# A new order of all stages, and rows of the gate written sorted by remainder

## The chip, the cores and the metric

The kernel runs on the 8 cores of one Trainium2 chip, each core with the same program and its own share of the data: four cores for each of the two sequences, each with one quarter of the final rows. The metric is the time of one execution on the device in microseconds, that of the slowest core. The engines of a core are TensorE (PE; its weight loads are PEld), VectorE (DVE), ScalarE (ACT), GpSimd (POOL) and SyncE (SP), which issues most DMAs.

## What is computed

Four layers follow one another on x of shape (2, 2048, 128), each `x = x + layer(layernorm(x))`. Cut to what matters:

```python
# 1: Mamba2 and an MLP (heads 4 x 64, state 64)
zxbcdt = u @ W_in                             # z (256), xBC (384), dt (4)
xBC = silu(causal_conv4(xBC) + conv_b)        # x_s (256), B (64), C (64)
h[t] = exp(dt*A) * h[t-1] + dt*x_s[t] B[t]    # state; the scan
y = h C + D * x_s
h = u + rmsnorm(y * silu(z), norm_w) @ W_out  # the gate
x = x + h + silu(rmsnorm(h, rms_w) @ w1 + b1) @ w2 + b2
# 2 and 4: rows and weight quantised in blocks of 32 to fp6, then x @ W.T + bias
# 3: a long convolution along the sequence: irfft(rfft(x) * rfft(filter)), filter from an MLP
```

## The kernel before

A core computes its whole sequence of 2048 rows up to the third layer, and the last steps for its own quarter. The sequence is cut into 4 blocks of 512 rows, 8 pairs of 256 and 16 chunks of 128. A row t of a block is 4q + s; the remainder s (four classes, S = 4) is what the stages behind the gate are sorted by, because block tokens lie on the partitions as 4 rows per partition.

The scan runs chunk by chunk. For a pair j TensorE projects x, z and B, C (`project`, `project_z`, `project_bc`, called x.j, z.j, bc.j below), VectorE runs the convolution of x (`conv`), ScalarE takes the silus (`silu_x`, `silu_z`, `silu_bc`), TensorE turns x (`x_turn`), ScalarE copies it (`take_xn`, xn.j) and GpSimd weighs it (`inputs`, in.j). For a chunk c TensorE makes `products` (prod.c), VectorE scans the decays (`decays`), weighs (`weigh`) and scales C (`decayed_c`, cte.c), TensorE computes `state` and `scan`, ScalarE decays the state (`decayed_state`, hd.c), VectorE adds it (`carry`, line 834) and adds D x_s to the output (`collect`, line 844), and then multiplies by silu(z) into GB (`gate`, line 857). The gate reads YT and ZT in the order of the rows, with a step of 4 elements, and writes GB sorted by remainder, in runs of 32.

After the four chunks of a block i, TensorE sums squares (`rows_ss`, ss.i) and projects (`rows_out`, rowsout.i); VectorE, GpSimd and ScalarE normalise (`gate_norm`, `gate_root` = groot.i, `h_rows`, `mean_squares` = ms.i, `h_norm`, `h_root` = hroot.i, `make_hn`); TensorE turns the rows (`hn_turn`) and runs the MLP (`up`, `down`), ScalarE its silus; VectorE adds (`mlp_out`). Then come the quantising (VectorE `quants` and `quantised` = qA.i and qB.i, GpSimd `quantised` = quant.i), its turn (`q_turn`), the product (`ffn`, `ffn_out`) and the block's part of the convolution (`block_dft`, `convolve`, `select`). The filter's transform is made beside the first chunks (`filter_first` = f1, `filter_second` = f2, `filter_bias` = fbias, `filter_dft` = fdft, `filter_spectrum` = fspec, `filter_quad`). The decays of the first 4 chunks (group 0) and of the other 12 (group 1) are made by `step_sums`, `decay_sums` (decsums), `decay_turn`, `take_rows` and others; SP stores ROWS to DRAM and reads the rows back, broadcast to all partitions. Behind the reads for group 0 SP issues the late loads of the MLP's and the quantiser's parameters, for which `weights`, `quantised_weight` and `add_bias` (bias.i) wait.

The order on each engine is written out by a planner's tables. All engines loop over slots t; a stage with number s in the table of its engine is issued at slot s (chunks repeat every 8 slots, pairs every 16), and stages of one slot go in the order of the loop's lines. The numbers order stages within an engine only; a semaphore holds an instruction until what it reads is there and what it overwrites has been read. No engine passes a waiting instruction.

Of the kernel before, what the change touches and what calls it, by code (L numbers as in the profile page):

```python
# [63 lines left out]
def build(nc, x, w_in, conv_w, conv_b, dt_bias, a_log, d_param, norm_w, w_out, rms_w, mlp_w1, mlp_b1,  # L64
          mlp_w2, mlp_b2, f_w1, f_b1, f_w2, f_b2, q_w, q_b, masks, dft, idft, pos, pick, out):
    ctx = ExitStack()
    with ctx:
# [282 lines left out]
        POOL_MLP = (65, 95, 143, 176)  # L350
        POOL_LN3 = (108, 146, 187, 219)
        POOL_FFN = (67, 123, 154, 194)
        POOL_ROOT2 = (88, 142, 169, 198)
# [1560 lines left out]
```

## Time and profile before

| | |
|---|---|
| median of 3 runs | 243.48 us (243.3 to 245.88) |
| profiled execution | 241.64 us |
| its span, slowest core (core 2) | 239.7 us |
| spans of the cores | 234.6 to 239.7 us |
| PE busy | 200.8 us, 84% of the span |
| DVE busy | 188.2 us, 78% |
| ACT busy | 131.8 us, 55% |
| POOL busy | 100.9 us, 42% |

A busy share is an average over stages. Times in the rows below are microseconds from the start of the span of core 2; the mean of one instruction is in nanoseconds. A matmul in fp32 shows as two instructions in the trace. A row of the timeline gives the start, the length, the engine, the line of the kernel, the operation, what it writes and reads, the count of instructions merged into the row and, in brackets, how long the engine stood idle before it and what released it.

### The profile page before, as it was taken

Reading aid. Unit: us, or ns where it says so; the run is one execution under the profiler, and the core shown is the slowest. Engines: PE = TensorE matmul, PEld = TensorE weight load, DVE = VectorE, ACT = ScalarE, POOL = GpSimd, SP = SyncE. Lnnn points to the kernel's source line nnn. Section 1 sums busy time; section 2 is a strip of 40 time slices with the busy share of each in tenths; the row PEclk is TensorE's granted clock in tenths of the full one; section 3 lists DMA queues with packets and bytes.
Section 4 is the critical chain, followed back from the end, with each engine's and each line's share of the span. In section 5 each row is a group of like instructions: output and inputs, shape, how many; then the busy total and the mean of one; then the engine's idle time right before and its main releaser. Section 6 shows DMA issues by size and latency. Waiting matters only on the chain.

```text
span 239.7 us, 4285 instructions; the slowest of 8 cores (234.6 to 239.7 us)
## 1 busy us (share of the span) xinstructions
PE 200.8 (84%) x1335; PEld 162.9 (68%) x1335; DVE 188.2 (78%) x525; ACT 131.8 (55%) x385; POOL 100.9 (42%) x122
## 2 busy tenths in 40 slices
PE   0547879989898998699979999969987959978983
PEld 0424558568875785587856769848975859877883
DVE  2229562999899999637799998996884988799992
ACT  2025768798518562595649658656785637230031
POOL 6020330270497459692342974076247044200051
PEclk9999998899999999799979999985995886888887
DMA  4790496000059823112005400200000000000001
GB/s 129 188 220 12 122 144 144 0 0 3 8 167 124 108 55 80 32 35 52 16 1 84 51 0 4 87 1 0 3 1 0 3 1 0 0 3 0 0 1 44
DMA packets 13462, 11.53 MB, mean 48 GB/s; under 512 B 3712, under 2 KB 10048, under 8 KB 13376
## 3 DMA queue, kind: packets, MB, share of 16 engines
q1 hardware_dynamic: 12256, 11.19, 22.8%
q10 hardware_dynamic: 1184, 0.08, 0.4%
q8 instruction: 10, 0.16, 0.3%
...
## 4 chain that ended last, share of the span: by engine, by line
PE 29%; DVE 26%; issue 16%; POOL 12%; ACT 8%; DMA 6%; SPq 1%; DVEq 0%; POOLq 0%; ACTq 0%
DMA FW<-in_L_attn_b_W_dram 6%; PE bank L1757 4%; DVE XC L743 3%; PE bank L1569 3%; PE bank L1717 3%; PE bank L1704 3%; PE bank L1740 3%; POOL WX L498 2%; PE bank L1502 2%; DVE ES L807 2%; DVE FILT L1001 1%; PE bank L1727 1%; DVE YT L844 1%; PE bank L1558 1%; DVE GB L857 1%
## 5 line engine op out<-in xcount | busy, mean ns | idle before, releaser
L1757 PE MATMUL bank<-MK 128*128 128x128 f32 x162 | 24.4, 320 | 5.0 <-DVE reg L895 2.7
L1757 PEld LDWEIGHTS bank<-MK 128*128 128x128 f32 x162 | 23.0, 230 | 6.3 <-DVE reg L895 2.9
L743 DVE SCALAR_TENSOR_TENSOR XC<-XR,CW,XC 128x256 f32<-128x256 f32 x48 | 23.0, 544 | 4.4 <-ACT XC L1166 4.4
L498 POOL TENSOR_TENSOR WX<-XN,DWT 128x512 f32<-128x512 f32 x8 | 12.6, 1581 | 31.4 <-ACT XN L1202 23.9
L807 DVE TENSOR_TENSOR_SCAN ES<-rows,MK 128x512 f32<-128x512 f32 x16 | 22.0, 1377 | 0.1
L1248 ACT ACTIVATE reg<-bank,B 128x256 f32<-128x256 f32 x32 | 14.2, 474 | 11.2 <-PE bank L1704 11.0
L1569 PE MATMUL bank<-UT,WBC 128*128 128x256 f32 x64 | 18.2, 435 | 0.0
L1704 PE MATMUL bank<-reg,W 128*128 128x256 f32 x64 | 18.1, 439 | 0.2
L1704 PEld LDWEIGHTS bank<-reg,W 128*128 128x128 f32 x64 | 13.7, 228 | 4.0 <-ACT reg L1248 0.5
L1569 PEld LDWEIGHTS bank<-UT,WBC 128*128 128x128 f32 x64 | 13.7, 221 | 3.1 <-issue 1.0
L1717 PEld LDWEIGHTS bank<-W,reg 128*128 128x128 f32 x128 | 15.3, 196 | 0.2
L1717 PE MATMUL bank<-W,reg 128*128 128x128 f32 x128 | 15.3, 279 | 0.0
...
L1656 PE MATMUL bank<-CTE,HS 64*64 64x128 f32 x128 | 14.2, 299 | 0.0
L1653 PE MATMUL bank<-MT,XDT 128*64 128x128 f32 x128 | 13.7, 292 | 0.3
L953 DVE SCALAR_TENSOR_TENSOR X<-bank,rs,reg 128x128 f32<-128x128 f32 x20 | 5.9, 346 | 9.6 <-PE bank L1740 9.5
L826 DVE TENSOR_TENSOR MT<-ES,bank 128x512 f32<-128x512 f32 x16 | 10.9, 679 | 2.5 <-ACT BN L1209 2.5
L1558 PE MATMUL bank<-UT,WI 128*128 128x256 f32 x32 | 12.3, 523 | 0.6 <-ACT XN L1202 0.6
L857 DVE TENSOR_TENSOR GB<-YT,ZT 128x256 f32<-128x256 f32 x16 | 12.4, 776 | 0.0
L521 POOL TENSOR_TENSOR rgate<-gvar,NEGH 128x4 f32<-128x4 f32 x4 | 4.4, 1093 | 16.1 <-DVE gvar L865 16.1
L1502 PE MATMUL bank<-reg,FW 128*128 128x512 f32 x8 | 6.2, 866 | 5.3 <-DMA FW<-in_L_attn_b_W_dram 3.2
L1512 PE MATMUL bank<-MK,UN 128*128 128x128 f32 x16 | 2.9, 313 | 9.0 <-DVE UN L702 8.1
(199 smaller groups left out, 544.2 us busy)
## 6 DMA issues: line engine op xcount, KB each, us to landing
...
```

The source lines that it names most:

```text
L498: pool.tensor_tensor(flat(WX[:, u]), flat(XN[:, u]), wide(DWT, j), ALU.mult).then_inc(wx_ready, 1)
L743: ins = dve.scalar_tensor_tensor(out=dst, in0=XR[:, u, m, k:k + PT], scalar=CW[:, m, k:k + 1], in1=dst, op0=ALU.mult, op1=ALU.add)
L807: dve.tensor_tensor_scan(ES[:, :, :].rearrange("p h t -> p (h t)"), DAR[:, c % 4, :], IDENT4, 0.0, ALU.mult, ALU.add).then_inc(es_ready, 1)
L857: dve.tensor_tensor(GB[:, i % 2, :, :, k * P // S:(k + 1) * P // S], by_class(YT[:, c % 2]), by_class(ZT[:, c // 2 % 4, :, c % 2 * P:(c % ...
L1248: act.activation(H1T[:, u, f], UP_B[(FM * u + f) % 3], ACT.Silu, bias=B1[:, f:f + 1]).then_inc(h1_ready, 1)
L1558: mm = pe.matmul(X_B[:, m * PT:(m + 1) * PT], WI[:, DIN + m * P:DIN + (m + 1) * P], UT[:, cols], start=True, stop=True)
L1569: mm = pe.matmul(BC_B, WBC[:, k, :], UT[:, j * PT + k:(j + 1) * PT + k], start=(k == 0), stop=(k == TAPS - 1))
L1653: pe.matmul(y_of(hh), XDT[:, j % 2, e, hh, :], MT[:, c % 3, hh, :], start=True, stop=False)
L1656: mm = pe.matmul(y_of(hh), HS[n, c % 2, hh // 2], CTE[n, c % 2, hh // 2], start=False, stop=True)
L1704: pe.matmul(UP_B[k % 3], W1[:, f * P:(f + 1) * P], HNT[:, u], start=True, stop=True).then_inc(up_psum, 1)
L1717: mm = pe.matmul(OUT_B[:, s * D:(s + 1) * D], H1T[:, u, f, o:o + P], W2[:, f, :], start=(f == 0), stop=(f == FM - 1))
L1757: pe.matmul(bank[7][:, 0:P], IDENT, IDENT, start=True, stop=True)
```

## The change

Two things. First, the tables of all five engines' loops get new numbers, so that nearly every stage has a new slot. What moves past what, on each engine, is in the tables of the diff. Second, the rows are sorted by remainder one step earlier: `silu_z` reads its bank in order and writes ZT sorted, a step of 64 elements from one element to the next; `collect` reads in order and writes YT sorted, with a step of 32 elements; `gate` then reads both in runs of 32 elements without a stride and writes GB as before.

```diff
-        PE_SUMS = (-4, 12, 16)
-        PE_SUMS0 = (-62, -36, -33)
-        PE_X = -40
-        PE_F1 = (-38, -6, 3, -23)
-        PE_FILTER = (14, 18, 19, 20, 29, 30, 33, 49)
+        PE_SUMS = (-4, 1, 9)
+        PE_SUMS0 = (-45, -24, -21)
+        PE_X = -39
+        PE_F1 = (-22, -8, -6, -17)
+        PE_FILTER = (13, 19, 20, 22, 25, 26, 26, 47)
...
-        PE_DFT1 = (117, 150, 193, 227)
-        PE_SS = (45, 70, 111, 138)
-        PE_TURN = (55, 89, 126, 154)
-        PE_QUANT = (83, 120, 162, 197)
-        PE_ROWS = (45, 69, 110, 138)
+        PE_DFT1 = (122, 152, 208, 227)
+        PE_SS = (39, 69, 110, 147)
+        PE_TURN = (55, 88, 135, 159)
+        PE_QUANT = (84, 122, 159, 197)
+        PE_ROWS = (37, 70, 115, 147)
...
-        ACT_SQ = 18
-        ACT_RAW = -37
-        ACT_SZ = -10
-        ACT_GROUP0 = (-46, -33, -25)
-        ACT_GROUP = (-2, 14, 21)
+        ACT_SQ = 15
+        ACT_RAW = -39
+        ACT_SZ = -13
+        ACT_GROUP0 = (-40, -25, -22)
+        ACT_GROUP = (-2, 3, 9)
...
-        DVE_CTE = -7
-        DVE_GATED = 8
-        DVE_FB = (10, 12, 15, 23)
-        DVE_WEIGHTS = (19, 17)
-        DVE_FFN = (101, 130, 156, 199)
-        DVE_SELECT = (106, 146, 184, 216)
-        DVE_GATE = (43, 71, 114, 136)
-        DVE_HROWS = (47, 75, 116, 139)
-        DVE_QB = (70, 113, 150, 195)
-        DVE_NORM = (52, 81, 121, 148)
+        DVE_CTE = -10
+        DVE_GATED = 6
+        DVE_FB = (8, 10, 11, 16)
+        DVE_WEIGHTS = (0, 14)
+        DVE_FFN = (99, 121, 166, 198)
+        DVE_SELECT = (105, 126, 178, 225)
+        DVE_GATE = (42, 74, 114, 142)
+        DVE_HROWS = (44, 77, 115, 145)
+        DVE_QB = (71, 113, 162, 194)
+        DVE_NORM = (48, 81, 118, 164)
...
-        POOL_VF = (33, 37, 48, 66)
-        POOL_GATE = (43, 73, 122, 159)
-        POOL_NORM = (52, 87, 141, 159)
-        POOL_QUANT = (81, 125, 165, 197)
-        DVE_VF = (23, 23, 45, 53)
+        POOL_VF = (27, 28, 45, 70)
+        POOL_GATE = (37, 75, 117, 149)
+        POOL_NORM = (53, 84, 129, 158)
+        POOL_QUANT = (75, 126, 159, 194)
+        DVE_VF = (18, 21, 36, 53)
...
                 for m in range(M):
-                    ins = dve.scalar_tensor_tensor(out=YT[:, u, m], in0=XC[:, j % 4, m, e * P:(e + 1) * P],
-                                                   scalar=DPC[:, m:m + 1], in1=YA_B[:, m * P:(m + 1) * P],
+                    in_order = lambda row: row.rearrange("p (q s) -> p q s", s=S)
+                    ins = dve.scalar_tensor_tensor(out=YT[:, u, m].rearrange("p (s q) -> p q s", s=S),
+                                                   in0=in_order(XC[:, j % 4, m, e * P:(e + 1) * P]),
+                                                   scalar=DPC[:, m:m + 1], in1=in_order(YA_B[:, m * P:(m + 1) * P]),
                                                    op0=ALU.mult, op1=ALU.add)
...
-                by_class = lambda rows: rows.rearrange("p m (q s) -> p m s q", s=S)
-                dve.tensor_tensor(GB[:, i % 2, :, :, k * P // S:(k + 1) * P // S], by_class(YT[:, c % 2]),
-                                  by_class(ZT[:, c // 2 % 4, :, c % 2 * P:(c % 2 + 1) * P]), ALU.mult).then_inc(gate_ready, 1)
+                dve.tensor_tensor(GB[:, i % 2, :, :, k * P // S:(k + 1) * P // S], YT[:, c % 2].rearrange("p m (s q) -> p m s q", s=S),
+                                  ZT[:, c // 2 % 4].rearrange("p m (s q) -> p m s q", s=S)[:, :, :, c % 2 * P // S:(c % 2 + 1) * P // S],
+                                  ALU.mult).then_inc(gate_ready, 1)
...
-                act.activation(ZT[:, j % 4], Z_B[:, :].rearrange("p (m t) -> p m t", t=PT), ACT.Silu)\
+                act.activation(ZT[:, j % 4].rearrange("p m (s q) -> p m q s", s=S),
+                               Z_B[:, :].rearrange("p (m q s) -> p m q s", m=M, s=S), ACT.Silu)\
                     .then_inc(z_silu, 1)
```

Read as orders of stages, the tables give on TensorE ..., decsums.0, x.1, f1.0, turn of the decays 0, bc.0, f1.3, x_turn(0), z.0 at the head (before: f1.0, decsums.0, turn, x.1, f1.3, bc.0, ...); prod.6, ss.0, x.5 with rowsout.0 ahead of state.5 (before: prod.6, x.5, ss.0, rowsout.0); and qturn.3, ffn.3, dft1.2 (before: dft1.2, qturn.3, ffn.3). On VectorE: `decays` 1, `weights`, carry.0; gate.1, `quantised_weight`, `decays` 3, fbias.3, fspec.0, carry.2, collect.2, `weigh` 3, fspec.1 (before: carry.2, collect.2, `weights`, `weigh` 3, fbias.3, fspec.0, fspec.1, gate.2); fspec.2 ahead of gate.4; at the end of the scan hnorm.2, ffnout.1, carry.15, collect.15, convolve 0.0, gate.15, select.1, convolve 1.0, mlp_out(2), and then hrows.3, qB.2, hnorm.3, ffnout.2 (before: hrows.3, select.1, hnorm.3, qB.2, ffnout.2). On ScalarE sq.2 goes ahead of make_hn(0), hd.7 behind the silus of the first MLP block and silu_z(4), and hd.9 behind xhat(0), silu_z(5) and variance2(0). On GpSimd groot.0 and in.3 go ahead of filter_quad(2).

## Rows read from the trace of the kernel before

**Rows 1.** Busy us and instructions of each engine by stretch of core 2

```profile
42.00:114.00 72.00, 65.91 (x489) 51.05 (x488) 62.70 (x128) 45.60 (x115) 41.62 (x51) 0.96 0.29 55
...
126.00:162.00 36.00, 33.82 (x276) 25.79 (x272) 34.79 (x93) 25.05 (x89) 19.71 (x18) 0.98 0.20 38
...
162.00:240.00 78.00, 64.91 (x406) 58.80 (x406) 61.44 (x203) 34.19 (x119) 24.55 (x31) 0.79 0.02 4
```

**Rows 2.** The gate's line: nanoseconds of one instruction, least, median, most

```profile
L857 DVE TENSOR_TENSOR GB<-YT,ZT x16: 599/623/1616, 46.5 to 161.5; 128x256 f32<-128x256 f32 x16
```

**Rows 3.** Groups by line and shape: busy us, mean ns, idle before

```profile
L844 DVE SCALAR_TENSOR_TENSOR YT<-XC,DPC,bank 128x128 f32<-128x128 f32 x32 | 9.5, 337 | 0.0
...
L672 DVE TENSOR_TENSOR QV<-XH,qs 128x256 f32<-128x256 f32 x10 | 3.8, 417 | 0.0
...
L1139 ACT ACTIVATE UT<-bank 128x512 f32<-128x512 f32 x4 | 2.3, 598 | 4.2 <-PE bank L1512 4.2
```

**Rows 4.** Timeline of ScalarE at the head

```profile
17.24 1.01 ACT L1166 ACTIVATE XC<-bank,CB,CW 128x256 f32<-128x256 f32 x2
...
21.32 0.37 ACT L1347 ACTIVATE ROWS<-bank 16x255 f32<-16x255 f32 x1 [0.69 <-PE bank L1548]
...
26.29 0.63 ACT L1181 ACTIVATE XC<-XC 128x512 f32<-128x512 f32 x1
```

**Rows 5.** Timeline of TensorE at the head

```profile
16.93 2.08 PE L1502 MATMUL bank<-reg,FW 128*128 128x512 f32 x2 [3.24 <-DMA FW<-in_L_attn_b_W_dram]
...
21.07 1.92 PE L1558 MATMUL bank<-UT,WI 128*128 128x256 f32 x4
...
26.90 3.62 PE L1569 MATMUL bank<-UT,WBC 128*128 128x256 f32 x8
```

**Rows 6.** Timeline of GpSimd: the first wait for the late loads

```profile
42.18 1.27 POOL L587 TENSOR_TENSOR X<-X,B 128x512 f32<-128x512 f32 x1 [6.08 <-DMA QB<-in_L_ffn_bias_dram]
```

**Rows 7.** Timeline of VectorE between 45 and 67 us

```profile
45.09 0.29 DVE L834 TENSOR_TENSOR HS<-HD_,bank 128x128 f32<-128x128 f32 x1 [0.25 <-issue]
...
61.61 0.48 DVE L787 TENSOR_SCALAR WO<-WO,NW 128x128 f32<-128x128 f32 x2
...
66.00 0.69 DVE L780 TENSOR_TENSOR ZS<-ZS,bank 128x512 f32<-128x512 f32 x1 [0.95 <-PE bank L1618]
```

**Rows 8.** Timeline of TensorE at chunk 2

```profile
61.24 1.06 PE L1601 MATMUL bank<-FW,reg 128*128 128x128 f32 x8
...
62.13 1.06 PE L1618 MATMUL bank<-FILT,G 128*128 128x128 f32 x8
```

**Rows 9.** Timeline of TensorE at the first block's sums

```profile
81.75 1.13 PE L1558 MATMUL bank<-UT,WI 128*128 128x256 f32 x4
...
82.72 1.84 PE L1668 MATMUL bank<-ONES,SQ 128*128 128x1 f32 x16
...
84.43 2.03 PE L1680 MATMUL bank<-WO,GB 128*128 128x128 f32 x16
```

**Rows 10.** Timeline of GpSimd: the third filter quad

```profile
87.64 1.41 POOL L383 TENSOR_TENSOR VF<-AB 128x256 f32<-128x256 f32 x2 [0.17 <-DVE AB L781]
```

**Rows 11.** Timeline of ScalarE: a square and a state's decay

```profile
97.43 0.61 ACT L1216 ACTIVATE SQ<-GB 128x512 f32<-128x512 f32 x1
...
113.98 0.57 ACT L1339 ACTIVATE HD_<-HS,ETOT 128x64 f32<-128x64 f32 x2
```

**Rows 12.** Timeline of VectorE in block 2

```profile
173.30 0.29 DVE L895 SCALAR_TENSOR_TENSOR reg<-bank,reg 128x128 f32<-128x128 f32 x1 [0.90 <-PE bank L1717]
...
178.27 0.74 DVE L1030 SCALAR_TENSOR_TENSOR XSEL<-X,PICK,XSEL 128x512 f32<-128x512 f32 x1
...
181.48 0.72 DVE L926 TENSOR_TENSOR XQ<-QV,qs 128x256 f32<-128x256 f32 x1
```

**Rows 13.** Timeline of GpSimd in block 3

```profile
179.17 1.01 POOL L521 TENSOR_TENSOR rrms<-gvar,NEGH 128x4 f32<-128x4 f32 x1 [2.61 <-DVE gvar L886]
```

**Rows 14.** Timeline of ScalarE in block 3

```profile
180.44 1.26 ACT L1231 ACTIVATE reg<-reg,rrms 128x128 f32<-128x128 f32 x4
```

More of the change, by code:

```diff
@@ L318, in build @@
-        ACT_QUANT = (83, 121, 171, 215)
+        PE_Z = -13
+        PE_X = -39
+        PE_SUMS = (-4, 1, 9)
+        PE_UN = (-61, -10, -10, -7)
+        PE_SUMS0 = (-45, -24, -21)
+        PE_F1 = (-22, -8, -6, -17)
+        PE_F2 = (5, 7, 13, 18)
+        PE_FILTER = (13, 19, 20, 22, 25, 26, 26, 47)
+        PE_FFN = (91, 133, 160, 201)
+        PE_DOWN1 = (62, 110, 146, 185)
+        PE_DFT0 = (115, 148, 189, 210)
+        PE_DFT1 = (122, 152, 208, 227)
+        PE_SS = (39, 69, 110, 147)
@@ new lines, in build @@
+        PE_TURN = (55, 88, 135, 159)
+        PE_QUANT = (84, 122, 159, 197)
+        PE_UP0 = (58, 92, 137, 167)
+        PE_UP1 = (58, 106, 140, 172)
+        PE_DOWN0 = (58, 108, 145, 184)
+        PE_ROWS = (37, 70, 115, 147)
+        PE_WEIGHT = 35
+        ACT_XN = -14
+        ACT_HD = -2
+        ACT_BN = -9
+        ACT_SQ = 15
+        ACT_SX = -18
+        ACT_RAW = -39
+        ACT_SZ = -13
+        ACT_SBC = -18
+        ACT_UT = (-58, -17, -17, -10)
+        ACT_ALOG = -48
+        ACT_GROUP0 = (-40, -25, -22)
@@ L319, in build @@
+        ACT_GROUP = (-2, 3, 9)
+        ACT_GELU = (-21, -4, 0, 0)
+        ACT_WEIGHT = 37
+        ACT_TURN = (51, 86, 124, 175)
+        ACT_N3 = (112, 141, 198, 227)
+        ACT_HAT = (66, 109, 139, 196)
+        ACT_VAR2 = (69, 117, 152, 196)
+        ACT_VAR3 = (106, 126, 193, 222)
+        ACT_NORM = (47, 81, 123, 174)
+        ACT_UP0 = (51, 92, 124, 190)
+        ACT_UP1 = (51, 100, 124, 192)
+        ACT_MS = (46, 78, 116, 141)
+        ACT_QUANT = (81, 119, 184, 208)
         DVE_CARRY = 3
@@ L349, in build @@
-        POOL_NORM = (52, 87, 141, 159)
[L350 to L353, printed above, removed]
-        POOL_QUANT = (81, 125, 165, 197)
-        DVE_VF = (23, 23, 45, 53)
-        ACT_FEVEN = (20, 22, 36, 39)
-        ACT_EVEN = (119, 149, 214, 228)
+        DVE_CONVX = -25
+        DVE_STATS = -19
+        DVE_ROWS = -16
+        DVE_GROUP0 = (-40, -32, -16)
+        DVE_GROUP = (-4, -1, 15)
@@ new lines, in build @@
+        POOL_STATS = (-63, -28)
+        POOL_WBC = -31
+        POOL_IN = -8
+        POOL_BIAS = (-1, 24, 106, 122)
+        POOL_VF = (27, 28, 45, 70)
+        POOL_GATE = (37, 75, 117, 149)
+        POOL_NORM = (53, 84, 129, 158)
+        POOL_MLP = (68, 88, 141, 163)
+        POOL_LN3 = (106, 143, 187, 201)
+        POOL_FFN = (79, 130, 147, 188)
+        POOL_ROOT2 = (102, 129, 182, 200)
+        POOL_QUANT = (75, 126, 159, 194)
+        DVE_VF = (18, 21, 36, 53)
+        ACT_FEVEN = (9, 20, 28, 31)
@@ L359, in chunk @@
+        ACT_EVEN = (113, 150, 202, 230)
         def chunk(t, first, c0):
```

49 lines of the change are left out of this document (7 added, 42 removed).

## Prediction

> **What bounds the kernel now.** I read the busy time by stretch first, then the groups of instructions by line and shape for prices, then each engine's timeline around the places where the order changes. Between 42 and 114 us VectorE is busy for 62.7 of 72 us and TensorE for 65.9; between 126 and 162 us it is 34.8 and 33.8 of 36; from 162 us to the end TensorE's granted clock averages 0.79 and no engine is full [rows 1]. The bound changes hands every few microseconds, so each stage is priced where it stands. The reader should see one thing: engines take their work strictly in their own order, so an early place for one stage is a late place for what stands behind it.
>
> **The change, part by part.** The profiled execution took 241.64 us, its span 239.7 and 1.9 around it; the median of the three runs is 243.48. The sum is made in profiled time and added to the median.
>
> *The gate.* 16 products of 128x256 take 599 ns at best, 623 in the median [rows 2]; the outliers up to 1616 stand beside GpSimd work. A VectorE product of the same size, read in pieces of 32 elements without a stride, takes 417 L672 in [rows 3]. So 0.2 us each, 3.3 us of VectorE time, of which only what stands where VectorE sets the pace counts.
>
> *The strided writes.* No row shows one. What is nearest is a strided read: on VectorE from SBUF, two strided inputs, (623 - 417) / 256 = 0.8 ns per element; on ScalarE from PSUM none, since the take of UT, strided on one side only, takes about 598 ns for 512 elements L1139 in [rows 3], which is 0.6 us for the same shape as silu of z. A collect has one strided side out of three, as UT has one out of two, so I take UT's price, nothing, for the 32 collects (337 ns each L844 in [rows 3]) and the 8 silus. The other end is the gate's: 0.8 x 128 = 0.1 us per collect, 3.3 us in all, and 0.4 us per silu, beside ScalarE's idle 26 of 72 us [rows 1]. Below nothing is out: no access becomes shorter there. The gate's row shows that a step of 16 bytes is not free. The Trainium skill ("SBUF — State Buffer", section on the DMA port swizzle) says that a line has 16 bytes, that each access crossing into a new line pays, and also that four fp32 can be strided over for free. The first half agrees with the gate's row, the free four do not (623 against 417), and the row decides; by the free four the gate would gain nothing and the sum would be some 1 us higher.
>
> *Head, up to the first carry.* decsums.0 leaves its place behind f1.0, which waits for its load until 16.93 [rows 5]; but the turn of the decays into rows now stands behind x.1 and f1.0. x.1 can start when raw.0 ends, 17.24 + 1.01 = 18.25 [rows 4]; x.1 1.92 and f1.0 2.08 [rows 5] end near 22.1, the turn near 22.5, so ROWS is taken 1.2 us later than at 21.32 [rows 4]. bc.0, though, is sent right after the turn instead of at 26.90 [rows 5]: it ends near 26.1 and not 30.5. silux.0 (26.29 + 0.63 [rows 4], 1.2 later) ends at 28.1, so silubc.0 starts 2.4 us earlier, and with f1.2 (0.9) now ahead of stepsums.1 some 1.5 us of this reach the scan of chunk 0. VectorE's weights(), however, moves from 61.61 to just ahead of carry.0, and it waits for the late loads. On SP these are queued behind the store and the reads of the rows, so they move with ROWS: bias.0, released by the last of them at 42.18 [rows 6], tells 42.18 + 1.2 = 43.4. With its own 0.9 us (0.48 for WO [rows 7], about as much for W1) carry.0 comes at 44.3 instead of 45.09 [rows 7]. **-0.8**. Behind weights() stand carry, collect, and through them state.1 on TensorE. Its bounds: -1.5 if the loads land early; a loss if they land past 44.2.
>
> *To the fifth chunk (79 us).* weights() is gone from 61.61: -0.9. Four gates: -0.8. The wait of 0.95 before filter_spectrum(1) [rows 7] is gone: -0.95. New is a wait ahead of carry.2: fbias.3 and fspec.0 now stand before it, and need f2.3 and fdft.1. In before's time f2.3 runs 61.24 to 62.2; z.2 (1.1, by L1558 in [rows 9]) and fdft.1 (1.0) follow [rows 8], to 64.2. VectorE would be there at 60.9 with 0.66 us of fbias.3 to do between: it stands 1.3 + 1.3 = **+2.6**. Together **-0.05**. takerows.1, ten microseconds earlier, and quantised_weight cost nothing: VectorE and SP stand elsewhere.
>
> *First MLP block (to carry.8, 112.3).* fspec.2 moves up, but on GpSimd groot.0 and inputs(3) now stand ahead of filter_quad(2). ss.0 starts at 82.72 [rows 9]; with x.5 (1.0) behind it and rowsout.0 (1.9) ahead it ends at 85.4. groot.0 1.0 and in.3 2.1 follow, so the quad starts at 88.6 instead of 87.64 [rows 10]: +0.9. Less the square (0.5) taken out ahead of xn.4 and x.6 [rows 11], and less hd.7 (0.5, as L1339 in [rows 11]) out of the silus: **-0.1**. carry.7 waits longer for hd.7, covered by carry.8's wait for the scan; without that cover the four silus and the silu of z now ahead of hd.7, each at most as long as UT's take, would cost 5 x 0.6 = 3 us.
>
> *To the end of the scan (160).* Before 126 us two gates 0.4 and hd.9 (0.5, [rows 11]) behind xhat.0: **-0.9**. After that TensorE is full [rows 1] and the gates give nothing.
>
> *Tail.* carry.15 (0.2), collect.15 (0.5), gate.15 (0.4) and select.1 (0.7) now stand between ffnout.1 and mlpout.2, 1.8 us in place of work done before the wait for ffn.1; mlpout.2 had 0.9 of slack [rows 12]: **+0.9**. And hnorm.3 moves behind the rest of the quantising. In before, hrows.3 is followed by select.1 (178.27) and hnorm.3, and hroot.3 starts at 179.17 [rows 13]; the quantising then ends at 181.48 + 0.72 [rows 12]. Now its 3.2 us come first, less select.1's 0.7, and less 0.3 because mkhn.3 began only at 180.44 where hroot.3 had ended at 180.2 [rows 14]: **+2.2**. Behind hroot.3 stand GpSimd's half of the quantising, mkhn.3, hnturn.3, and in TensorE's order qturn.2 and ffn.2, so ffnout.2 and all of the last block come later. dft1.2 behind ffn.3, select.2 and the swapped variances move inside VectorE's full stretch and cost nothing; their cover is VectorE's work up to the last mlpout.
>
> Sum: -0.8 - 0.05 - 0.1 - 0.9 + 0.9 + 2.2 = +1.25, so 242.9 in profiled time and 243.48 + 1.25 = **244.7** for the median: no change that can be told, as I take 1% (2.4 us) for the least that can.
>
> **Rivals.** *Faster:* VectorE sets the pace through all chunks. TensorE is ahead far enough that f2.3 and fdft.1 are done when asked for (2.6 saved), and ten more gates count (2.0): 240.1. For it: VectorE's 34.8 of 36 us [rows 1]. Against it: TensorE's order puts fdft.1 behind scan.2 and z.2, and TensorE is as full. *The strided writes pay the read's price:* 16 pairs of collects x 0.2 = 3.2 us, VectorE pacing: 247.9. For it speaks the gate's own row, against it UT's. By the skill's rule on lines each of these writes crosses into a new one, which is this case. *weights() holds carry.0:* a loss from 44.2 on, one for one; the loads' last reads queue behind 12 broadcasts of rows, and landing at 46.0 puts carry.0 at 46.9 and the time at 244.7 + 2.6 = 247.3. Against it: they were through at 42.18 behind the same queue [rows 6]. *The gate doesn't get faster*, because its pieces of 32 cost as the stride did: 1.2 us back, 245.9; L672 speaks against it.
>
> **How the numbers follow.** No change as summed: 0.44, with the gate that doesn't gain inside it. Faster: 0.28, as the waits that I charge are single places that a shift of a microsecond can close, and the tail's two losses are only 3.1 us. Slower: 0.28, of which the writes 0.17 and the late loads 0.11. The range, 239.8 to 248.0, takes in the faster case and both slower ones at their worked-out times. The likeliest case alone lies between 242.5 and 246.
>
> **What would show it.** Right: gates near 420 ns and collects still near 337; carry.0 within half a microsecond of 44.3 with weights() just ahead; a stand of VectorE of 2 us or more ahead of carry.2 that ends on fdft.1; hroot.3 some 3 us behind hrows.3; ffnout.2 to mlpout.3 unchanged in length. Wrong: collects at 430 ns; TensorE running the last blocks at another clock than before, which I have left as it is; or GpSimd's and VectorE's products meeting at other places than now, as the 1616 ns gate shows they can.

## The result, and the profile after

The changed kernel is slower: 251.62 us in the median of 5 runs (250.84 to 252.57), the kernel before 243.94 (243.3 to 245.88) in 5; ratio 1.033, interval 1.029 to 1.037. The forecast was 244.7 in a range of 239.8 to 248.0: wrong in size, and on the wrong side of the line it drew between no change and slower. The profiled execution took 251.13 us, its span 249.1 on core 1.

The groups by line and shape on VectorE (busy us, mean ns of one | idle before):

```profile
L858 DVE TENSOR_TENSOR GB<-YT,ZT 128x256 f32<-128x256 f32 x16 | 11.5, 720 | 0.0
L845 DVE SCALAR_TENSOR_TENSOR YT<-XC,DPC,bank 128x128 f32<-128x128 f32 x32 | 11.1, 425 | 0.0
```

and, of the gate and of silu of z, least, median and most in nanoseconds:

```profile
L858 DVE TENSOR_TENSOR GB<-YT,ZT x16: 412/420/1491, 45.7 to 176.1; 128x256 f32<-128x256 f32 x16
L1177 ACT ACTIVATE ZT<-bank x8: 1054/1076/1102, 33.2 to 146.3; 128x512 f32<-128x512 f32 x8
```

The gate fell from 623 [rows 2] to 420 ns; a collect grew from 337 [rows 3] to 425, and silu of z from 593 to 1076. VectorE's waits (in all, times, longest) tell where the rest is:

```profile
DVE X L955 <- PE bank L1743: 9.9, 3, 6.4
DVE HS L834 <- ACT HD_ L1342: 7.5, 1, 7.5
...
DVE reg L880 <- PE bank L1683: 4.6, 2, 2.8
...
DVE X L955 <- POOL reg L571: 3.7, 1, 3.7
```

The line of hrows (L880, L878 before) and ffnout's wait for GpSimd (L571) cost nothing of the kind in the kernel before, and the longest wait of ffnout (L955) was 3.5 us there.

The slowest core sets the time, and the cores' heads differ: carry.0 comes at 42.4 to 45.1 us before and at 41.3 to 45.6 after. So stages are compared as means over the eight cores of the profiled execution, from one milestone on VectorE to the next, and in brackets stands what the clock took: the length times (1 - granted clock), with the granted clock read from the busy time by stretch. This bracket counts every microsecond at the lower clock, those in which TensorE stood anyway too, so it is a bound on what the clock cost and not the cost: to the end it falls by 3.3 us while the stage falls by 0.5. "Span" is the mean of the cores' spans over a run's executions (237.2 to 237.5 for the kernel before, run again beside each set of experiments). In some executions of every kernel a few cores stand at a lower granted clock from beginning to end and the time is some per cent longer; ratios and spans leave these out, and e10 and e8 (but for its cores 2 to 5), whose profiled execution was one, are not read by stage.

| run | ratio (interval) | span | carry.0 to 4 | 4 to 8 | 8 to 14 | to mlpout.2 | to ffnout.2 | to the end |
|---|---|---|---|---|---|---|---|---|
| before | 1 | 237.4 | 33.0 (0.0) | 33.7 (2.1) | 45.6 (3.2) | 15.3 (1.5) | 12.2 (2.2) | 51.2 (5.8) |
| after | 1.033 (1.029-1.037) | 246.6 | 33.8 (1.1) | 36.3 (4.8) | 44.3 (4.0) | 19.0 (1.3) | 15.8 (5.9) | 50.6 (2.5) |
| e9 | 1.035 (1.028-1.042) | 246.2 | 34.2 (1.5) | 36.7 (4.9) | 44.3 (3.3) | 18.6 (1.1) | 15.7 (5.3) | 50.6 (2.6) |
| e1 | 1.051 (1.045-1.058) | 248.3 | 34.0 (1.4) | 37.3 (5.6) | 43.8 (2.7) | 18.8 (0.9) | 15.9 (4.7) | 50.6 (2.3) |
| e2 | 0.998 (0.994-1.002) | 236.1 | 32.2 (0.0) | 33.4 (1.6) | 46.5 (3.5) | 15.0 (1.6) | 12.3 (2.3) | 50.8 (4.4) |
| e3 | 1.021 (1.014-1.027) | 240.2 | 33.8 (1.4) | 35.6 (4.0) | 44.5 (3.1) | 16.1 (0.0) | 11.8 (1.0) | 50.6 (2.4) |
| e4 | 1.033 (1.024-1.042) | 244.5 | 33.6 (1.4) | 34.0 (3.1) | 44.5 (3.9) | 18.7 (1.3) | 15.5 (4.9) | 50.6 (2.7) |
| e5 | 1.037 (1.031-1.043) | 244.6 | 33.8 (1.0) | 36.5 (4.5) | 44.7 (3.6) | 18.7 (1.3) | 13.4 (3.9) | 50.6 (2.4) |
| e6 | 1.027 (1.022-1.032) | 243.6 | 34.7 (1.7) | 36.7 (4.8) | 44.5 (2.9) | 17.3 (0.2) | 13.9 (2.9) | 50.6 (2.5) |
| e7 | 1.025 (1.020-1.031) | 242.8 | 33.7 (1.3) | 33.2 (3.4) | 44.1 (2.9) | 18.4 (0.9) | 16.2 (5.8) | 50.6 (2.7) |
| e8 | 1.006 (1.000-1.012) | 236.5 | | | | | | |
| e10 | 1.042 (1.037-1.048) | 246.2 | | | | | | |
| e11 | 0.994 (0.991-0.998) | 235.8 | 32.6 (0.6) | 33.1 (1.6) | 45.5 (3.1) | 15.0 (1.4) | 12.0 (1.7) | 51.1 (3.6) |
| e12 | 1.001 (0.998-1.005) | 237.9 | 33.3 (0.3) | 34.4 (2.6) | 45.8 (2.9) | 15.0 (1.1) | 12.2 (2.0) | 50.9 (4.3) |
| e13 | 1.032 (1.023-1.041) | 244.4 | 33.4 (0.8) | 34.6 (2.6) | 44.3 (2.9) | 18.6 (1.1) | 15.5 (4.6) | 50.7 (2.9) |
| e14 | 1.031 (1.022-1.039) | 244.5 | 34.1 (1.7) | 36.5 (4.6) | 44.4 (3.5) | 18.7 (1.2) | 13.4 (1.3) | 51.0 (2.7) |
| e15 | 0.984 (0.975-0.993) | 233.4 | 32.4 (0.2) | 32.2 (0.6) | 45.6 (3.0) | 14.9 (0.6) | 11.3 (0.3) | 51.1 (6.0) |

After against before: +0.8, +2.7, -1.3, +3.7, +3.6, -0.5, and -0.2 for carry.0 itself; 8.7 us in all.

**The first block.** The timeline of all engines of the changed kernel, around carry.2 and then where TensorE waits for it (start, length, engine, line, what it writes and reads, idle time before and what ended it):

```profile
59.66 1.22 DVE L807 TENSOR_TENSOR_SCAN ES<-rows,MK 128x512 f32<-128x512 f32 x1
...
62.86 0.75 DVE L771 SCALAR_TENSOR_TENSOR FILT<-bank,PICK,FB2P 128x512 f32<-128x512 f32 x1 [1.98 <-PE bank L1604]
...
64.61 0.69 DVE L780 TENSOR_TENSOR AB<-AB,bank 128x512 f32<-128x512 f32 x1 [1.00 <-PE bank L1621]
...
65.82 0.28 DVE L834 TENSOR_TENSOR HS<-HD_,bank 128x128 f32<-128x128 f32 x1
...
72.86 1.89 PE L1572 MATMUL bank<-UT,WBC 128*128 128x256 f32 x8
...
76.78 0.44 PE L1642 MATMUL bank<-WX,BN 128*64 128x128 f32 x4 [2.03 <-DVE YT L845]
...
80.68 1.61 PE L1582 MATMUL bank<-UT,WI 128*128 128x256 f32 x4
```

VectorE stands (is idle) 1.98 us for f2.3 and 1.00 for fdft.1 ahead of carry.2, 3.0 against the forecast 2.6. Ten microseconds on, TensorE stands 2.03 us ahead of state.4, and z.3 behind it takes 1.61 instead of the 1.03 of the other z. The busy time by stretch (PE, PEld, DVE, ACT, POOL, then the granted clock) of the same core shows why:

```profile
74.00:76.00 2.00, 0.75 (x4) 0.32 (x2) 2.00 (x3) 0.00 (x0) 2.00 (x2) 1.00 0.00 0
...
78.00:80.00 2.00, 2.00 (x14) 1.27 (x13) 1.84 (x4) 0.66 (x3) 0.00 (x0) 0.61 0.47 105
80.00:82.00 2.00, 2.00 (x8) 1.78 (x8) 1.69 (x4) 1.71 (x4) 0.00 (x0) 0.54 0.73 116
```

Behind the stand the clock falls to its lower level, 1.2 GHz (0.5), within the first of the last two stretches, and comes back at the end of the second: from 79 to 81 us it is 0.50 throughout, from 82 us on 1.00. On all eight cores of the changed kernel TensorE stands 2.0 us there and the clock falls. In the kernel before it stood 1.08 to 1.10 us ahead of state.4, and the clock stayed at 1.00 behind that on seven cores of eight (on core 2 from 48 to 92 us). What follows is one chain, in the timeline of all engines:

```profile
86.28 1.95 PE L1671 MATMUL bank<-ONES,SQ 128*128 128x1 f32 x16
88.26 0.16 DVE L867 TENSOR_SCALAR gvar<-bank 128x4 f32<-128x4 f32 x1 [1.88 <-PE bank L1671]
...
88.50 1.02 POOL L521 TENSOR_TENSOR rgate<-gvar,NEGH 128x4 f32<-128x4 f32 x1 [11.44 <-DVE gvar L867]
...
98.80 1.02 POOL L521 TENSOR_TENSOR rrms<-gvar,NEGH 128x4 f32<-128x4 f32 x1
99.86 1.28 ACT L1234 ACTIVATE reg<-reg,rrms 128x128 f32<-128x128 f32 x4 [4.17 <-POOL rrms L521]
...
115.55 0.29 DVE L834 TENSOR_TENSOR HS<-HD_,bank 128x128 f32<-128x128 f32 x1 [0.88 <-PE bank L1659]
```

ss.0 starts 3.8 us later after carry.0 than before (mean 41.7 against 37.8), and groot.0, inputs(3), the filter quad, hroot.0, mkhn.0 and in the end carry.8 stand behind it. In the mean over the cores carry.8 follows mkhn.0 by 14.9 us, and by 15.5 in the kernel before: the whole loss is made ahead of mkhn.0.

**The tail**, in the same view:

```profile
159.66 2.05 PE L1752 MATMUL bank<-reg,G 128*128 128x128 f32 x8 [1.30 <-ACT reg L1295]
...
161.49 3.04 PE L1683 MATMUL bank<-WO,GB 128*128 128x128 f32 x16
...
164.77 1.12 DVE L880 SCALAR_TENSOR_TENSOR reg<-bank,rgate,UN 128x128 f32<-128x128 f32 x4 [2.79 <-PE bank L1683]
...
168.96 1.27 POOL L571 TENSOR_TENSOR reg<-reg,QB 128x512 f32<-128x512 f32 x1
...
170.32 0.35 DVE L955 SCALAR_TENSOR_TENSOR X<-bank,rs,reg 128x128 f32<-128x128 f32 x1 [3.69 <-POOL reg L571]
...
177.32 0.40 ACT L1280 ACTIVATE reg<-X,NM 128x128 f32<-128x128 f32 x1 [2.77 <-DVE NM L965]
...
178.88 0.61 ACT L1219 ACTIVATE SQ<-GB 128x512 f32<-128x512 f32 x1
...
179.64 2.45 PE L1671 MATMUL bank<-ONES,SQ 128*128 128x1 f32 x16 [2.03 <-ACT SQ L1219]
...
185.95 1.13 DVE L880 SCALAR_TENSOR_TENSOR reg<-bank,rgate,UN 128x128 f32<-128x128 f32 x4 [1.82 <-PE bank L1683]
...
189.63 1.01 POOL L521 TENSOR_TENSOR rrms<-gvar,NEGH 128x4 f32<-128x4 f32 x1 [6.07 <-DVE gvar L888]
...
191.42 1.27 PE L1693 MATMUL bank<-MK,reg 128*128 128x128 f32 x4 [2.93 <-ACT reg L1234]
```

Two things that no step of the prediction priced stand here. On TensorE rowsout.2 is behind dft0.0, which waits for ScalarE's norm3.0; so hrows.2 waits 2.79. On ScalarE var3.1 is ahead of sq.7 and waits 2.77 for VectorE's mean; so ss.3 comes after TensorE has stood 2.03 us, and again the lower clock follows, through rowsout.3 (busy time by stretch):

```profile
178.00:180.00 2.00, 0.36 (x4) 0.39 (x4) 1.92 (x6) 1.49 (x7) 0.86 (x2) 1.00 0.00 0
...
182.00:184.00 2.00, 2.00 (x10) 2.00 (x10) 1.88 (x9) 2.00 (x6) 1.57 (x2) 0.50 0.00 0
```

hroot.3 starts 3.7 us behind hrows.3 (the forecast for hnorm.3's place was some 3), and TensorE's next stand, 2.93 us ahead of hnturn.3, has the lower clock behind it once more.

### The profile page after: what moved, and what is told of

It is laid out like the page before. It is cut to its first block, busy times and chain, and to the rows that moved or that the text cites. A ratio compares the mean times of both kernels' runs of the same rounds, so it can differ in the third digit from the quotient of the medians.

```text
span 249.1 us, 4287 instructions; the slowest of 8 cores (242.0 to 249.1 us)
## 1 busy us (share of the span) xinstructions
PE 203.0 (81%) x1335; PEld 164.4 (66%) x1335; DVE 184.2 (74%) x525; ACT 135.6 (54%) x385; POOL 100.3 (40%) x122
## 4 chain that ended last, share of the span: by engine, by line
issue 26%; POOL 21%; DVE 20%; PE 17%; ACT 8%; DMA 6%; ACTq 1%; DVEq 0%; POOLq 0%
DMA CBC<-in_L_attn_a_conv_b_dram 6%; ACT L1135 3%; DVE XC L743 2%; PE bank L1707 2%; POOL VF L383 2%; POOL rs L521 2%; PE bank L1743 2%; PE bank L1572 2%; POOL rrms L521 2%; PE bank L1720 2%; POOL VF L385 2%; POOL reg L571 1%; DVE FILT L1003 1%; POOL VF L514 1%; PE bank L1561 1%
## 5 line engine op out<-in xcount | busy, mean ns | idle before, releaser
L1760 PE MATMUL bank<-MK 128*128 128x128 f32 x162 | 20.9, 286 | 6.6 <-DVE reg L897 2.9
L743 DVE SCALAR_TENSOR_TENSOR XC<-XR,CW,XC 128x256 f32<-128x256 f32 x48 | 22.2, 529 | 5.4 <-ACT XC L1168 5.4
L498 POOL TENSOR_TENSOR WX<-XN,DWT 128x512 f32<-128x512 f32 x8 | 11.7, 1460 | 34.2 <-ACT XN L1205 34.2
L1760 PEld LDWEIGHTS bank<-MK 128*128 128x128 f32 x162 | 19.4, 197 | 7.9 <-DVE reg L897 3.1
L955 DVE SCALAR_TENSOR_TENSOR X<-bank,rs,reg 128x128 f32<-128x128 f32 x20 | 5.9, 347 | 13.7 <-PE bank L1743 9.9
L1720 PEld LDWEIGHTS bank<-W,reg 128*128 128x128 f32 x128 | 15.3, 194 | 0.3
L1572 PEld LDWEIGHTS bank<-UT,WBC 128*128 128x128 f32 x64 | 13.9, 224 | 2.3
L1720 PE MATMUL bank<-W,reg 128*128 128x128 f32 x128 | 15.3, 278 | 0.0
L1659 PE MATMUL bank<-CTE,HS 64*64 64x128 f32 x128 | 15.0, 314 | 0.0
L1561 PE MATMUL bank<-UT,WI 128*128 128x256 f32 x32 | 11.4, 489 | 3.3 <-ACT XC L1168 3.3
L1752 PE MATMUL bank<-reg,G 128*128 128x128 f32 x64 | 11.1, 336 | 3.1 <-ACT reg L1295 3.1
L1752 PEld LDWEIGHTS bank<-reg,G 128*128 128x128 f32 x64 | 10.2, 247 | 4.0 <-issue 4.0
L1342 ACT ACTIVATE HD_<-HS,ETOT 128x64 f32<-128x64 f32 x32 | 9.2, 340 | 5.5 <-DVE HS L834 5.4
L834 DVE TENSOR_TENSOR HS<-HD_,bank 128x128 f32<-128x128 f32 x16 | 4.5, 279 | 10.2 <-ACT HD_ L1342 7.5
```

The lines of the kernel that those rows point to most:

```text
L743: ins = dve.scalar_tensor_tensor(out=dst, in0=XR[:, u, m, k:k + PT], scalar=CW[:, m, k:k + 1], in1=dst, op0=ALU.mult, op1=ALU.add)
L1561: mm = pe.matmul(X_B[:, m * PT:(m + 1) * PT], WI[:, DIN + m * P:DIN + (m + 1) * P], UT[:, cols], start=True, stop=True)
L1572: mm = pe.matmul(BC_B, WBC[:, k, :], UT[:, j * PT + k:(j + 1) * PT + k], start=(k == 0), stop=(k == TAPS - 1))
L1659: mm = pe.matmul(y_of(hh), HS[n, c % 2, hh // 2], CTE[n, c % 2, hh // 2], start=False, stop=True)
L1720: mm = pe.matmul(OUT_B[:, s * D:(s + 1) * D], H1T[:, u, f, o:o + P], W2[:, f, :], start=(f == 0), stop=(f == FM - 1))
L1752: mm = pe.matmul(DFT_B[e][:, r, g * P:(g + 1) * P], G[:, 2 * e + g, r, :], N3[:, 2 * e + g, :], start=True, stop=True)
```

## Experiments

**e1, the order alone.** The after kernel with the three code hunks undone, all tables new.

> The new order with all rows in natural order again: collect and silu of z write without a stride, the gate's product reads with one. Theory A (the loss is in the places of the new order): the gate goes back from 420 to 620 ns, a collect from 425 to 337 ns, silu of z from 1076 to 593 ns; per chunk VectorE changes by 0.20 - 2 x 0.088 = +0.02 us, ScalarE's part is off the path, so 250.5 to 252. Theory B (the strided writes cost it: 8 x 0.48 on ScalarE ahead of hd and 32 x 0.088 on VectorE): 244 to 247.

254.86 us against 241.82; 1.051. The loss lies on the order's side, as theory A has it, though above its range: without the sorted rows the new order is another 2.1 us of span slower than e9. Theory B is out.

**e2, the strides alone.** The before kernel with the three hunks.

> The old order with the sorted rows: strided writes, gate without a stride. Theory A: VectorE 16 x (0.176 - 0.203) = -0.4 us, ScalarE +0.48 per silu of z where it has slack: 243 to 244.7. Theory B: 247 to 250.

241.63 against 241.82; 0.998: theory A. The span falls by 1.2 us. In detail (least, median and most ns):

```profile
L858 DVE TENSOR_TENSOR GB<-YT,ZT x16: 410/426/1391, 47.4 to 163.9; 128x256 f32<-128x256 f32 x16
L1177 ACT ACTIVATE ZT<-bank x8: 1042/1070/1082, 34.1 to 150.1; 128x512 f32<-128x512 f32 x8
```

The lengths are those of the changed kernel, yet VectorE gains, because a collect's longer end is overlapped: from the start of a pair of collects to the next instruction the median over all cores is 0.52 us before and 0.53 with the sorted rows; for the gate it is 0.54 and 0.34, and for silu of z, where the next instruction has nothing to wait for, 0.49 and 0.87.

**e12, only the collected rows sorted**, in the old order:

```
- by_class = lambda rows: rows.rearrange("p m (q s) -> p m s q", s=S)
- dve.tensor_tensor(..., by_class(YT[:, c % 2]), by_class(ZT[...]), ALU.mult)
+ dve.tensor_tensor(..., YT[:, c % 2].rearrange("p m (s q) -> p m s q", s=S),
+                   ZT[...].rearrange("p m (q s) -> p m s q", s=S), ALU.mult)
```

> The old order, the collected rows sorted and silu of z in natural order, so that the gate reads one input in order and one with the stride of 16 bytes. If each strided input costs the gate its own share, it takes about 520 ns; if one strided input is enough for the whole price, 620 ns; if only two are, 420 ns. Collect 425 ns, silu of z 593 ns. The time: 0 to -1 us against the kernel before, with 520 ns 16 x (0.176 - 0.10) = +1.2 us of VectorE work.

The time is that of the kernel before (1.001), and one strided input costs the gate the whole price:

```profile
L858 DVE TENSOR_TENSOR GB<-YT,ZT x16: 601/616/1584, 45.9 to 163.2; 128x256 f32<-128x256 f32 x16
```

**e9, the change again**, beside e10 to e12.

> The changed kernel itself, on the chip of the other runs. If its loss does not hang on the chip, the ratio to the kernel before is again 1.029 to 1.037 and the mean of its cores' spans is 9 us above that of the kernel before.

252.87 against 242.47, 1.035; the span 8.8 us longer. As expected.

**e3, the tail's places back.**

```
- PE_ROWS = (37, 70, 115, 147)      + PE_ROWS = (37, 70, 114, 147)
- ACT_VAR3 = (106, 126, 193, 222)   + ACT_VAR3 = (106, 130, 193, 222)
- DVE_NORM = (48, 81, 118, 164)     + DVE_NORM = (48, 81, 118, 161)
- POOL_FFN = (79, 130, 147, 188)    + POOL_FFN = (79, 123, 147, 188)
- POOL_BIAS = (-1, 24, 106, 122)    + POOL_BIAS = (-1, 24, 106, 142)
```

> The changed kernel with five stages of the tail back in the old places: rowsout.2 ahead of dft0.0 on TensorE, sq.7 ahead of var3.1 on ScalarE, hnorm.3 ahead of qB.2 on VectorE, ffnres.1 ahead of quant.1 and bias.3 behind mlpres.2 on GpSimd. Theory A: from carry.14 to ffnout.2 the mean over the cores goes back from 34.8 us towards 27.6; with carry.15, collect.15, gate.15 and select.1 still between ffnout.1 and mlpout.2 some 0.9 us of it stays, and 0.5 us that the last blocks had won back is lost again: 251.6 - 7.3 + 0.9 + 0.5 = 245.7. Rival (these places only hide another wait in the same stretch, which then ends last): 249 or more.

246.58 against 241.82, near theory A's 245.7. In the mean over the cores carry.14 to ffnout.2 falls from 34.8 to 27.9 us, and the time at the lower clock, counted as in the table, from 7.1 to 1.0. The 0.8 us that stays ahead of mlpout.2 is the forecast price of carry.15 and what stands with it. The span falls by 6 us against e9, the ratio by less (1.021): in the traced execution one core had carry.0 at 48.2 us.

**e5, hnorm.3 alone** (DVE_NORM as in e3).

> The changed kernel with hnorm.3 alone back ahead of qB.2 on VectorE, the one late place of the tail that the prediction priced (2.2 us). If that step is right by itself: hrows.3 to ffnout.2 goes from 9.92 to about 8.3 us in the mean over the cores and the time by the same 1.6 to 2.2 us, to 249.5 to 250 against 251.6. Rival (the tail's other late places hold ffnout.2 back anyway): the time stays at 251 to 252.

hrows.3 to ffnout.2, the stage behind the moved hnorm.3, falls from 9.9 to 7.9 us and the span by 1.5. (mlpout.2 to ffnout.2 falls from 15.8 to 13.4; 0.4 of this stands ahead of hrows.3, which hnorm.3 cannot move.) The time does not show it, 1.037: in the traced execution one core came to carry.0 at 49.6 us. So the step's size, 2.2, is nearly borne out in the stage and not in the time of the slowest core.

**e6, rowsout.2 and sq.7 alone** (PE_ROWS and ACT_VAR3 as in e3).

> The changed kernel with rowsout.2 back ahead of dft0.0 on TensorE and sq.7 back ahead of var3.1 on ScalarE, the two moves that the prediction passed over. Theory A: carry.14 to hrows.2 goes from 3.63 to 1.32 us, mlpout.2 to hrows.3 from 5.92 to 3.92 us, 4.3 us together: 247.3. Rival (ffnres.1, still behind mlproot.1 on GpSimd, holds ffnout.1 as before): only the second is won, 249.6.

1.027, the span 2.6 us shorter than e9's. carry.14 to hrows.2 goes to 1.33, mlpout.2 to hrows.3 to 3.92, as theory A has it; 0.6 us is lost again between hrows.2 and mlpout.2, where ffnres.1 still stands behind mlproot.1. Theory A in the two stages, between the two theories in the span.

**e4, the first block's places back** (PE_SS and PE_ROWS of block 0 to 42, DVE_GATE to 44, POOL_GATE to 42).

> The changed kernel with the first block's normalisation back in its old places: ss.0 and rowsout.0 behind x.5 on TensorE, gatenorm.0 behind weigh.6 on VectorE, groot.0 behind in.3 on GpSimd. Theory A: groot.0, the third filter quad, hroot.0 and mkhn.0 come earlier by up to the 2.7 us that carry.4 to carry.8 grew, and carry.8 with them: 249 to 249.7. Rival (carry.7's wait of 7.45 us for hd.7, behind the silu of z that now takes 1.08 us, sets carry.8): 251 to 252.

carry.4 to carry.8 falls from 36.3 to 34.0, the span by 1.6; the time, 1.033, is not told from e9's. carry.7 still waits 6.2 us for hd.7 in the mean (6.9 in the changed kernel), so this wait does not keep carry.8 where it was, as the rival has it: hd.7 stands behind the silus of the MLP block and comes earlier with mkhn.0.

**e7, fbias.3 and fspec.0 back** (DVE_FB[3] and DVE_VF[0] to 20).

> The changed kernel with fbias.3 and fspec.0 back behind weigh.3 on VectorE, so that carry.2 no longer stands behind f2.3 and fdft.1. Theory A (the wait only moves work that comes anyway): carry.1 to carry.2 falls from 10.5 to 7 to 7.5 us, carry.2 to carry.4 grows from 13.4 to 15.5 to 16.5, and the time falls by 0.3 to 1 us: 250.6 to 251.3. Rival (the wait of 2 to 3 us is lost in full): 248.6.

1.025, the span 3.3 us shorter: the rival's time, by another way. carry.1 to carry.2 falls to 6.9 us and carry.2 to carry.4 grows to 16.9, so that carry.4 comes no earlier, just as theory A has it; but carry.4 to carry.8 then falls from 36.3 to 33.2. With collect.2 earlier TensorE comes to state.4 1.1 us sooner, and to rowsout.0 3.1 sooner. Its stand ahead of state.4 is back at 1.09 to 1.15 us, and behind it the clock stays at 1.00, on all eight cores. Timeline of TensorE and the busy time by stretch, core 3:

```profile
76.60 0.44 PE L1642 MATMUL bank<-WX,BN 128*64 128x128 f32 x4 [1.15 <-DVE YT L845]
...
79.51 1.03 PE L1582 MATMUL bank<-UT,WI 128*128 128x256 f32 x4
```

```profile
78.00:80.00 2.00, 2.00 (x18) 1.49 (x16) 2.00 (x2) 1.23 (x4) 0.81 (x2) 1.00 0.66 151
```

So VectorE's wait ahead of carry.2 made TensorE's longer stand. e4 takes 2.4 us out of carry.4 to carry.8 and e7 3.1, at two places of one chain; e8 shows that the two do not add up.

**e10, weights() alone back** (DVE_WEIGHTS[0] to 19).

> The changed kernel with weights() alone back behind collect.2 on VectorE, so that carry.0 no longer waits for the late loads. Theory A (the loads hold carry.0 on some of the cores only: the traces so far show 0.7 to 2.9 us on 9 of 32 cores in the new order): the mean of the cores falls by 0.5 us or less, and the slowest core by 0 to 1 us: 250.6 to 251.6. Rival (the loads hold the slowest core in most executions): 249 to 250.

Nothing gained: 1.042, the span that of e9, the interval meeting e9's. Theory A allows this and its rival does not. The wait itself exists, on 2 of the 8 cores of the changed kernel (2.87 and 1.24 us; VectorE's timeline of core 4):

```profile
43.68 1.59 DVE L787 TENSOR_SCALAR WO<-WO,NW 128x128 f32<-128x128 f32 x2 [2.87 <-DMA QB<-in_L_ffn_bias_dram]
```

**e8, all of these back.**

> The changed kernel with every late place that the comparison found back where it was: the five of the tail, the four of the first block, fbias.3 and fspec.0 behind weigh.3, and weights() behind collect.2. Theory A (these few places are the whole loss): 251.6 - 6.3 - 2.0 - 0.7 - 0.5 = 242.1, below the kernel before in the same ratio, 0.985 to 1.0. Rival (the loss is spread over the whole order): 2 us or more remain above the kernel before, a ratio of 1.01 or more.

1.006 (1.000 to 1.012), from three executions, between the two theories. The twelve moved stages carry some five sixths of the loss in time, (1.0329 - 1.0055) / 0.0329, and by the span all of it: 236.5 us, beside 237.2 for the kernel before. On cores 2 to 5 of its trace carry.4 to carry.8 takes 33.0 us, where e4 alone leaves 34.0 and e7 alone 33.2.

**e13, TensorE's stand filled.** What made a late place cost twice? The order is the changed one; bc.3's products are issued twice ahead of state.4:

```
+ for _ in range(2 if j == 3 else 1):
      for k in range(TAPS):
          mm = pe.matmul(BC_B, WBC[:, k, :], ...)
```

> The changed kernel with the eight products of bc.3 issued twice, so that TensorE works on through the 2.0 us for which it stands ahead of state.4. In the changed kernel the granted clock falls to 0.5 some 2 us after that stand and stays there for 3 to 4 us; from carry.4 to carry.6 2.75 to 3.0 us at full speed are lost that way, 0.77 before the change. If the stand brings the fall (clock theory): the clock stays at 1.0 there, carry.4 to carry.6 falls from 16.2 to 14.5 to 15 us, and the mean of the cores' spans falls by 1 to 1.7 us though TensorE does 1.9 us more. Rival (the order alone makes it late): carry.4 to carry.6 stays at 16 us or grows.

Timeline of TensorE and the busy time by stretch, core 3:

```profile
75.00 3.62 PE L1573 MATMUL bank<-UT,WBC 128*128 128x256 f32 x16
78.91 0.44 PE L1643 MATMUL bank<-WX,BN 128*64 128x128 f32 x4 [0.28 <-DVE YT L845]
...
81.81 1.03 PE L1583 MATMUL bank<-UT,WI 128*128 128x256 f32 x4
```

```profile
80.00:82.00 2.00, 2.00 (x20) 1.43 (x17) 2.00 (x5) 1.23 (x4) 0.00 (x0) 1.00 0.68 129
82.00:84.00 2.00, 2.00 (x16) 1.84 (x16) 2.00 (x5) 2.00 (x4) 0.00 (x0) 1.00 0.78 77
```

The clock stays at 1.00, z.3 takes 1.03, and carry.4 to carry.6 falls from 16.1 (15.4 to 17.0) to 14.07 us (14.06 to 14.08 on all eight cores), with 1.7 us more work on TensorE (bc.3 takes 3.62 us for 1.89). The span falls by 1.7 us; the time, 1.032, is not told from e9's. In the stage the clock theory holds.

**e14, two stands of the tail filled**: down1.2's products twice, those of dft1.1 three times.

> The changed kernel with the products of down1.2 issued twice and those of dft1.1 three times, which fill two stands of TensorE, ahead of ss.3 (2.0 us) and ahead of hnturn.3 (2.9 us). From mlpout.2 to ffnout.2 the lower clock costs 5.3 to 5.9 us there, 2.2 before the change. Clock theory: the clock stays at 1.0 for most of that stage, rowsout.3, hnturn.3, qturn.2 and ffn.2 run at full speed, and mlpout.2 to ffnout.2 falls from 15.8 to about 13.5 us, the time by some 2 us. Rival (the places alone): 15.5 us or more.

```profile
182.00:184.00 2.00, 2.00 (x19) 2.00 (x19) 1.57 (x8) 2.00 (x7) 1.94 (x2) 1.00 0.00 0
184.00:186.00 2.00, 2.00 (x20) 2.00 (x19) 2.00 (x9) 1.69 (x10) 0.00 (x0) 1.00 0.00 0
...
192.00:194.00 2.00, 2.00 (x10) 2.00 (x10) 0.00 (x0) 0.39 (x1) 0.99 (x1) 0.50 0.04 8
```

mlpout.2 to ffnout.2 falls from 15.8 to 13.4 us, as the clock theory has it, and the bracket of the table from 5.9 to 1.3; the time, 1.031, is not told from e9's. hrows.3 is back at 3.93 us behind mlpout.2, though sq.7 still stands behind var3.1. The second stand was filled in part only (2.5 us remain of 2.9) and the lower clock stays behind it.

**e11, the old order with bn.14 ahead of var3.0** (ACT_VAR3[0] from 102 to 105) and the sorted rows.

> The old order with the sorted rows, and bn.14 ahead of var3.0 on ScalarE. In the run with the strides alone weigh.14 waits 1.71 us for bn.14, which stands behind var3.0 and the silu of z that is 0.48 us longer. If VectorE sets the pace there, carry.13 to carry.14 falls from 10.43 to about 9 us and the ratio to 0.992; if TensorE does, carry.14 comes earlier and mlpout.2 does not, and the ratio stays at 0.998.

0.994 (0.991 to 0.998), a little faster than the kernel before; carry.13 to carry.14 at 9.7, between the two.

**e15, e11 with TensorE's stands filled**: dft1.1 three times, and

```
  if i == 0:
+     bank7_read()
+     for _ in range(6):
+         pe.matmul(bank[7][:, 0:P], IDENT, IDENT, start=True, stop=True)
  hn_turn(i, 0)
```

> The old order with the sorted rows and bn.14 first (0.994 of the kernel before), with six products into a free bank ahead of hnturn.0, where TensorE stands 1.5 us, and dft1.1 issued three times ahead of hnturn.3, where it stands 3.2 us; the clock falls to 0.5 behind both. Clock theory: up.0 and down.0, and hnturn.3 to up.3, run at full speed: 1 us between carry.6 and carry.8, 1 to 1.5 us between hrows.3 and ffnout.3, so a ratio of 0.983 to 0.99. Rival (both stretches wait for other engines anyway): 0.994 again.

0.984 (0.975 to 0.993), from three executions: faster than both kernels, as the clock theory has it, and 2.4 us of span below e11; carry.6 to carry.7 10.8 us against e11's 11.6, hrows.3 to ffnout.2 7.4 against 8.1. The second stand is 1.09 us instead of 2.87, and behind it the clock stays up on four of the eight cores and falls on the other four. TensorE's clock there, in e11 (core 0) and then in e15 (core 7, one of those on which it stays up):

```profile
178.00:180.00 2.00, 0.03 (x1) 0.00 (x0) 2.00 (x9) 2.00 (x13) 1.01 (x1) 1.00 0.01 4
...
182.00:184.00 2.00, 2.00 (x8) 1.33 (x8) 0.00 (x0) 1.15 (x3) 1.93 (x2) 0.50 0.00 0
```

```profile
180.00:182.00 2.00, 0.77 (x5) 0.40 (x4) 1.93 (x4) 2.00 (x9) 1.77 (x4) 1.00 0.00 0
...
182.00:184.00 2.00, 1.82 (x13) 1.25 (x12) 0.23 (x1) 1.21 (x4) 1.92 (x3) 1.00 0.00 0
```

## Why the prediction was wrong, step by step

*The gate:* 0.2 us, as said (420 ns).

*The strided writes, priced at nothing:* the sign "collects still near 337" failed, and UT was the wrong row: the kernel strides UT's read from PSUM and silu of z's write, and the write took 1076 ns where UT took 598. The rival's 0.4 us per silu and 0.1 per collect were right as lengths (0.48 and 0.09), but its 3.2 us were not, since behind a pair of collects the next instruction starts 0.01 us later. In time the step held (e2). Of the Trainium skill's rule ("SBUF — State Buffer", section on the DMA port swizzle), the price of crossing into a new line agrees with e12; its free distance of four fp32, read as the prediction read it, does not, since 616 ns against 426 was paid for one input with just that step.

*The head, -0.8:* carry.0 came 0.2 us earlier in the mean. The six cores without the wait for the late loads came 0.8 us earlier in the mean, but the cores' heads differ by more than that from one execution to the next (e9's mean is 43.9 us, the kernel before's 43.6). Two of eight waited, as the rival on weights() had it; its 2.6 us are not in the time, since e10 gains nothing without the wait.

*To the fifth chunk, -0.05:* the wait had the size and the releaser that the step gave it (3.0 for 2.6). The stage still came out at +0.8, and what followed is the larger error: the step balanced the wait on VectorE alone, as work that only changes places. TensorE had no such balance: it stood for collect.3, then ran at the lower clock (e7 shortens the first and undoes the second).

*First MLP block, -0.1; measured +2.7.* This step failed. It counted what changes places next to ss.0, x.5 and rowsout.0, and left state.5 to prod.6, ahead of ss.0 in both orders, at before's times. They came 4.8 us later after carry.0 (39.5 against 34.7): 1.9 of this is rowsout.0, which was counted; 1.7 is the late start of state.4, and the rest falls among the products behind it, which ran at the lower clock; these two were not. The cover that it named for carry.7 shows no loss: its wait for hd.7 grew from 3.7 to 6.9 us in the mean, carry.8's own wait fell from 1.0 to 0.5, and carry.8 came no later behind mkhn.0. No run moves hd.7 back alone.

*To the end of the scan, -0.9:* -1.3.

*Tail, +0.9:* the step itself measured 0.8 (what e3 leaves). But its stage, to mlpout.2, grew by 3.7: rowsout.2 behind dft0.0 is missing from the sum, 2.3 us by carry.14 to hrows.2, and ffnres.1 behind mlproot.1, 0.6 (e6). Missing from the next stage is sq.7 behind var3.1, 2.0 by mlpout.2 to hrows.3; the prediction has "the swapped variances" among what costs nothing. *hnorm.3, +2.2:* its old place took 2.0 us out of hrows.3 to ffnout.2 (e5), which from before to after had grown by 1.6.

*The clock, "left as it is"*, was the missing term: it was named among what would prove the forecast wrong, and given no price. From before to after the loss by the clock grew from 2.1 to 4.8 us between carry.4 and carry.8 and from 2.2 to 5.9 between mlpout.2 and ffnout.2, the two stages that grew by 2.7 and 3.6. e13 and e14 show, with the order untouched, that TensorE's stand brings it there, and what it cost: with the stands filled 1.8 of the 2.7 us and 2.4 of the 3.6 are gone. Ahead of mlpout.2, where 3.7 us were lost, no stand was filled; the bracket there is no larger than before (1.3 against 1.5). The Trainium skill ("TensorE: Matmul & The Clock Gate", section on HAM oscillation) tells of a kernel in which bursts of products with waits between them fall back to the lower clock each time and pay for it each time. The traces agree for the stands of 2.0 us in the changed kernel, and not for every stand.

The faster rival fell with the wait that it called absent, and the gate that doesn't get faster with 420 ns. What stays open is which stands bring a fall. Behind 1.08 to 1.10 us it came on one core of eight ahead of state.4 (before) and on four of eight ahead of hnturn.3 (e15); behind 2.0 us ahead of state.4 it came on all eight cores of the changed kernel, and at once on six of eight in e3. Open too is what makes the clock fall behind ss.0 in the changed kernel (0.58 between 88 and 92 us) and behind ss.2 (0.50 between 157 and 158 us), where TensorE had not stood. The last 0.5% of e8 stands in the time of the slowest core and not in the span; three executions do not tell why.
